# Two attention openings: three blocks of query parts stored before the first is read back, features in memory order, output weights loaded last

**Profile.** How to read it: one execution, slowest core, us unless ns; L and a number is a source line. 1 busy time by engine, 2 the same in 40 slices (tenths; PEclk the granted TensorE clock), 3 DMA queues, 4 the chain that set the end, 5 groups by cost and what they waited for, 6 DMA issues and landing times. The chain is left out here.

```text
span 1467.2 us, 26633 instructions
## 1 busy us (share of the span) xinstructions
PE 1245.0 (85%) x7248; PEld 916.4 (62%) x7249; DVE 989.6 (67%) x3809; ACT 717.5 (49%) x1325; POOL 529.5 (36%) x545
## 2 busy tenths in 40 slices
PE   5769999988347999999999522699999859999997
PEld 3434555548335888888888422345555458999996
DVE  6378888734685555555555253778887379999995
ACT  4448887854024333333333252588888644444442
POOL 5354344310142444444444331214443312323321
PEclk9979999995588999999999855699999979999998
DMA  7744674104812333323333287435431000000000
GB/s 217 164 155 114 167 179 101 38 1 165 301 37 55 52 51 51 50 49 51 50 50 50 39 197 175 116 80 119 98 86 29 1 1 16 19 15 19 15 19 19
DMA packets 101582, 117.80 MB, mean 80 GB/s; under 512 B 23492, under 2 KB 85868, under 8 KB 101100
## 3 DMA queue, kind: packets, MB, share of 16 engines
q1 hardware_dynamic: 84480, 96.07, 24.6%
q0 software_dynamic: 13824, 18.88, 7.9%
q10 hardware_dynamic: 3180, 1.68, 0.5%
HBM read 78.42 MB, written 37.39 MB: 79 GB/s over the span
## 5 line engine op out<-in xcount | busy, mean ns | idle before, releaser
L1105 DVE CUSTOM_DVE_ANT_0 a_PS<-a_PS,a_raw 128x154 f32<-128x154 f32 x1024 | 291.8, 350 | 71.7 <-PE a_PS L817 70.0
L1072 ACT ACTIVATE a_E<-a_PS 128x512 f32<-128x512 f32 x320 | 188.8, 592 | 48.5 <-PE a_PS L852 24.3
L817 PEld LDWEIGHTS a_PS<-a_K,a_QS 96*128 96x128 bf16 x1024 | 84.1, 103 | 149.1 <-DVE a_rmax L1105 84.0
L1701 POOL DMA_INDIRECT acc_dram<-e_y,e_row_out x72 | 114.0, 1583 | 168.3 <-DVE e_y L1835 159.6
L817 PE MATMUL a_PS<-a_K,a_QS 96*128 96x154 bf16 x1024 | 141.2, 245 | 25.7 <-DVE a_rmax L1105 25.1
L1105 DVE DVE_READ_ACCUMULATOR2_ANT a_rmax<- 128x1 f32 x1024 | 143.7, 140 | 0.0
L1763 PE MATMUL e_yp<-m_W,e_hidT 128*128 x576 | 136.4, 380 | 0.8 <-ACT e_hidT L1798 0.8
L1763 PEld LDWEIGHTS e_yp<-m_W,e_hidT 128*128 128x128 f32 x576 | 103.8, 190 | 12.4 <-issue 1.2
L1744 PE MATMUL e_h<-e_W1high,e_xgT 128*128 x288 | 109.1, 419 | 1.1 <-DVE e_xgT L1821 1.0
L1744 PE MATMUL e_h<-e_W2high,e_xgT 128*128 x288 | 102.5, 397 | 6.8 <-DVE e_W2low L1815 6.8
L1798 ACT ACTIVATE e_hidT<-e_ht 128x512 f32<-128x512 f32 x72 | 43.1, 599 | 128.6 <-PE e_ht L1754 128.6
(11 more groups left out here) (272 smaller groups left out, 2925.8 us busy)
## 6 DMA issues: line engine op xcount, KB each, us to landing
query_parts<-a_parts SPq DMA_DIRECT2D x96, 128.0 KB
a_QS<-query_parts SPq DMA_DIRECT2D x48, 192.0 KB, 3.0
a_QS<-query_parts SPq DMA_DIRECT2D x48, 128.0 KB, 3.0
a_raw<-in_mask SPq DMA_DIRECT2D x14, 308.0 KB, 4.4
X<-in_x SPq DMA_DIRECT2D x4, 1024.0 KB, 11.3
W<-in_w1T SPq DMA_DIRECT2D x8, 512.0 KB, 5.0
xn_dram<-r_xn SPq DMA_DIRECT2D x8, 512.0 KB, 3.0
m_W<-in_w2T SPq DMA_DIRECT2D x8, 512.0 KB, 10.2
```

Source lines behind the costliest of these rows:

```text
L817: mm = e.matmul(S1[:, v % 2, i * SK:(i + 1) * SK], QS[0:ROWS, k, h, t * P:(t + 1) * P], K[0:ROWS, b % 2, h, :], start=(i == 0), stop=True, ...
L1072: e.activation(E[:, g % 2, j + 1, :], S2[:, G % 3, :], ACT.Exp).then_inc(exp_done, 1)
L1105: mx = e.tensor_tensor_reduce(s, s, M1[:, k, t, :], 1.0, -3e38, ALU.add, ALU.max, rmax[:, k, t, h:h + 1])
L1701: e.indirect_dma_start(out=acc_dram, out_offset=bass.IndirectOffsetOnAxis(ap=row_out[:, k, :], axis=0), in_=y[:, k, :], in_offset=None, co ...
```

**Starting point.**

| what | value |
|---|---|
| median of 3 runs | 1474.92 us |
| profiled execution: its time, its span | 1468.99 us, 1467.2 us |
| first attention's opening, end of its last split part (GpSimd) | 101.15 us |
| second attention's opening, start to end of its last split part 1 (ScalarE) | 851.45 to 929.97 us |
| ScalarE idle before part 0 for a store to land, 20 to 115 us | 21.9 us in 5 waits (longest 10.5) |
| the same, 850 to 950 us | 22.8 us in 4 waits (longest 11.1) |
| read back of a first block, median issue to landing, 850 to 945 us | 7.9 us (768 KB), 10.3 us (512 KB), 11.5 us (256 KB) |
| a block's mask for the first pass, 308 KB, median issue to landing | 4.4 us |

**Computes.**

```python
x = x + L0_xattn(layernorm(x), ctx, ctx, mask0, w_q, b_q, w_k, b_k, w_v, b_v, w_o, b_o)  # x: 4 x 1024 x 256, ctx: 4 x 154 x 256
x = x + L0_ffn(layernorm(x), ...)              # mixture of 8 experts, top 2
x = x + L1_xattn(layernorm(x), ctx, ctx, mask1, wo_w, wo_b)   # no query, key or value projection
x = x + L1_ffn(layernorm(x), ...)              # FP4-quantised linear layers
# both attentions: 16 heads of 16 features, softmax over 154 keys
Q = (query @ w_q.T + b_q).reshape(B, Sq, 16, 16).transpose(0, 2, 1, 3)      # L0; in L1, Q is the normed x itself
```

**Patch.** The issuing order of the opening: three stores, then the two read backs, each with another store behind it; the mask of the second block's first pass moves from behind store 2 to behind store 4, the second mask from behind store 3 to behind store 5, and the output weights to the end. In a chunk of 128 partitions the features are ordered feature-major (16 features x 8 heads) rather than head-major, so that a store's rows follow one another in DRAM as its partitions do. In the first attention this is got by reordering the columns of the query weights once on VectorE, and the bias by its load; in the second, by a strided write of ScalarE's normalised block.

```diff
@@ make_queries
+    def order_weights(e):
+        e.wait_ge(w_loaded, 32)
+        for m in range(KC):
+            e.tensor_copy(wq[:, :, m * P:(m + 1) * P].rearrange("p c (d h) -> p c d h", d=DK),
+                          wq_in[:, :, m * P:(m + 1) * P].rearrange("p c (h d) -> p c d h", d=DK)).then_inc(w_ordered, 1)
     def store(e, n):
         e.wait_ge(part2, n + 1)
         for m in range(KC):
             for c in range(3):
-                e.dma_start(query_parts[n, c, :, m * 8:(m + 1) * 8, :].rearrange("d h t -> h d t"),
-                            parts[:, n % 2, c, m, :]).then_inc(stored[n % 2], 16)
+                e.dma_start(query_parts[n, c, :, m * HM:(m + 1) * HM, :], parts[:, n % 2, c, m, :]
+                            ).then_inc(stored[n % 2], 16)
@@ normalise
-            e.activation(xn[:, n % 2, t, :], X[:, T, :], ACT.Identity, bias=shift[:, T:T + 1],
+            normalised, x = xn[:, n % 2, t, :], X[:, T, :]
+            if not projected:
+                normalised = normalised.rearrange("p (c d h) -> p c h d", c=KC, d=DK)
+                x = x.rearrange("p (c h d) -> p c h d", c=KC, d=DK)
+            e.activation(normalised, x, ACT.Identity, bias=shift[:, T:T + 1],
@@ attention, SyncE's queue
-            q_store(e, 0)
+            for n in range(3):
+                q_store(e, n)
             q_wait_stored(e, 0)
             load_first_queries(e, 0)
-            q_store(e, 1)
+            q_store(e, 3)
             q_wait_stored(e, 1)
             load_first_queries(e, 1)
-            q_store(e, 2)
+            q_store(e, 4)
             load_mask1(e, 1, 1)
-            load_output_weights()
-            q_store(e, 3)
-            load_mask2(e, 0, 1)
             if with_keys:
                 store_values(e)
-            q_store(e, 4)
+            q_store(e, 5)
+            load_mask2(e, 0, 1)
             if with_keys:
                 e.wait_ge(v_clear, 3)
                 e.wait_ge(values_stored, 16 * 2 * B)
                 load_values(e, 0)
-            for n in range(5, NB):
+            for n in range(6, NB):
                 q_store(e, n)
+            load_output_weights()
@@ attention, VectorE
             q_norms(e, 0)
+            if projected:
+                q_order_weights(e)
```

More of the change, by code:

```diff
@@ L332, in make_queries @@
 def make_queries(nc, tag, at, parts_from, room, sb, sem, PS, X, stats, ident, query_parts, projected):
+    HM = P // DK
+    assert HM * KC == H
     free = [at]
@@ L347, in make_queries @@
     if projected:
-        xnT, wq = put("xnT", [P, 2, KC, BLK]), sb("wq", [P, KC, D])
+        xnT, wq, wq_in = put("xnT", [P, 2, KC, BLK]), sb("wq", [P, KC, D]), put("wq_in", [P, KC, D])
         bqs = sb("bq", [P, KC])
+        free[0] -= KC * D * 4
     free[0] = max(free[0], parts_from)
@@ L357, in make_queries @@
     (measured, w_loaded, xn_ready, tp_ready, xnT_ready, qp_ready, part0,
-     rest_ready, part1, part2) = (sem(n) for n in (
+     rest_ready, part1, part2, w_ordered) = (sem(n) for n in (
          "measured", "wq_loaded", "xn_ready", "tp_ready", "xnT_ready", "qp_ready", "part0", "rest_ready", "part1",
-         "part2"))
+         "part2", "wq_ordered"))
     stored = [sem(f"stored{k}") for k in range(2)]
     def load_weights(e, wqT, bq):
-        e.dma_start(wq[:], wqT.rearrange("(c p) t -> p c t", p=P)).then_inc(w_loaded, 16)
-        e.dma_start(bqs[:], bq).then_inc(w_loaded, 16)
+        e.dma_start(wq_in[:], wqT.rearrange("(c p) t -> p c t", p=P)).then_inc(w_loaded, 16)
+        e.dma_start(bqs[:], bq.rearrange("(h d) m -> d h m", d=DK)).then_inc(w_loaded, 16)
+    def order_weights(e):
[3 more added lines that the diff above has]
+                          wq_in[:, :, m * P:(m + 1) * P].rearrange("p c (h d) -> p c d h", d=DK)).then_inc(w_ordered, 1)
     def store(e, n):
@@ L416, in project @@
             if n == 0:
-                e.wait_ge(w_loaded, 32)
+                e.wait_ge(w_ordered, KC)
             e.wait_ge(xnT_ready, KC * (n + 1))
@@ L464, in third_part @@
                         ALU.subtract).then_inc(part2, 1)
-    return load_weights, store, wait_stored, measure, norms, normalise, turn, context, project, first_part, remainder, second_part, \
+    return load_weights, order_weights, store, wait_stored, measure, norms, normalise, turn, context, project, first_part, remainder, second_part, \
         third_part, wait_parts, ln_scalar, x_loaded, xnT_ready, rest_ready
@@ L517, in attention @@
         projected, with_keys = projection is not None, key_inputs is not None
-        (q_weights, q_store, q_wait_stored, q_measure, q_norms, q_normalise, q_turn, q_context, q_project, q_first_part,
+        (q_weights, q_order_weights, q_store, q_wait_stored, q_measure, q_norms, q_normalise, q_turn, q_context, q_project, q_first_part,
          q_remainder, q_second_part, q_third_part, q_wait_parts, q_ln_scalar, x_loaded, q_turned, q_rest) = make_queries(
```

**Forecast.** Both openings were taken as bound by a loop through DRAM, part 0 of block n waiting for block n - 2's store, queued behind read backs. Gains of 8 + 1 = 9 us of 1474.92 gave 1466 us, 8 times in 10 between 1458 and 1472.5.

**Effect.** New time over old: 0.9965, so close to no change.

The kernel with the change takes 1468.47 us (median of 19 runs), the kernel before 1473.88 us in the runs beside it: a ratio of 0.9965, 95% interval [0.9955, 0.9974], so by the ratio 5.2 us less. The profiled executions took 1465.71 us (span 1463.9) and 1468.99 us (span 1467.2).

A forecast was written before the change was run, and what follows sets the result against it.

The forecast's parts named there:

- store rows in order, which should spread over more engines: Second attention's opening: stores with rows in order use more engines, raising the expected gain from about 7 us to 8.
- 41% busy share of one store: Second attention: the store of block 0 takes 6.6 us and keeps the DMA engines only 41% busy.
- The exchange in the second attention: Second opening: stores go earlier; in return block 0's read back is issued near 881 us instead of 873.28, landing near 892.
- hardly move: Second opening: first passes, which started at 892.6 us, hardly move, as the read back lands near 892.
- VectorE's row maxima: Second opening: the maxima end near 898 us, and the remainder of block 4 can follow them.
- the remainder of block 4: Second opening, VectorE: held by a wait that ended at 905.06 us, it can follow maxima ending near 898, about 7 us.
- The waits for stores in this opening: Second opening, ScalarE: idle 10.56 and 11.05 us for stores 1 and 2; block 3 starts near 879.5, block 4's wait goes.
- a gain of 1 us: First attention's opening: most of the gain is given back through the later mask, leaving 1 us.
- block 1's mask behind store 4: First opening: issued near 79 us instead of 63.25, landing near 84.5; block 5's last part starts near 87, not 86.16.
- The strided write and the weights' reordering: Both are short and mostly beside the path; strided writes slowing ScalarE appear only in the 1482 us adverse case.

**Why the prediction was right, and where it was wrong.**

The prediction was 1466 us in a range from 1458 to 1472.5, faster by over 0.2% with a chance of 0.78; the time is 1468.47 us, and the kernel is 5.2 us faster (ratio 0.9965). The direction and the size came out, but largely for another part of the change than the one that was to bring it, and the size in part by luck: one term was too small and two were too large.

**The main cause is the order of the features on the partitions, not the order of the queue.** With the feature order alone, on the queue order of before, the kernel took 1462.67 us, 0.9920 of the kernel before; with the new queue order alone it took 1472.57 us, 1.0007. With both it is at 0.9965: on top of the feature order, the new queue order costs about 6 us. The prediction gave the feature order 1 us ("store rows in order, which should spread over more engines") and the queue order nearly all of the gain. The phrase named the right outcome, more engines; the size was the error. A store's outermost loop went from 8 steps to 16. With that, the first store of the second attention was done 5.6 us after its first issue instead of 6.6, the DMA engines' busy share while it ran by itself went from 0.53 to 0.70, and a store behind a read back had landed in 12.4 us instead of 14.3. With 16 heads x 8 features on the partitions, so 16 steps but rows scattered in DRAM as before, the kernel took 0.9932 and the first store again 5.6 us: it is the count of outer steps, not the neighbourhood of the rows.

The Trainium skill, page "DMA: Bandwidth & Descriptors", section "Why a DMA increments its semaphore by 16 and not by 1", states that a transfer runs on the largest number of engines up to 16 that divides the slowest dimension of both sides. By that rule, so an estimate, the old stores (128 partitions against 8 heads) had 8 engines and the new ones 16; the busy shares bear it out in direction, though not as a doubling. The count of packets fits it too: with the feature order there are 768 more in a launch for the same data, 8 for each of the 96 stores. I had the 41% busy share of one store in hand and did not ask what the same store would show in a mix with a read back.

The queue order did work in the second opening (the time from the start of the second attention to its first exponential), as far as single profiles show: alone it brought it from 99.1 to 94.1 us. But the feature order alone brought it to 94.1 as well, and both together to 94.2, so there the two gains do not add; and in the first opening the queue order alone cost 5.0 us, where the feature order alone gained 4.2.

**The exchange in the second attention was priced too kindly.** The prediction had the read back of block 0 issued near 881 us and landing near 892, so that the first passes over its scores, at 892.6 (892.82 in the trace), "hardly move", and expected 8 us. The read back was issued at 884.42, behind the third store, and the first passes began at 896.68 after TensorE had waited 11.86 us for it. VectorE's row maxima, forecast to end near 898, ended at 902.20, and the remainder of block 4 (what its first bfloat16 part leaves over) behind them started 3.6 us sooner than before, not 7; the opening became 4.9 us shorter. That the place of the third store is the cause is shown by the kernel that changes only this: with two stores ahead of the first read back it took 1455.95 us, 0.9893 of the kernel before, with the second opening at 88.2 us instead of 94.2 (its time holds a shorter first opening too). The waits for stores in this opening had gone as predicted, from 22.8 us to under 1 us; they were replaced by a wait for the read back, which gates the same VectorE queue.

**The first attention was forecast as a gain of 1 us; its opening (up to its first exponential) became 4.1 us longer in the profiles.** The wait was the predicted one, GpSimd held by block 1's mask behind store 4, but its size was off: the mask, forecast to be issued near 79 us and to land near 84.5, was issued at 85.00 and landed at 90.0, and the last part of block 5 started at 92.38 instead of the predicted 87. The mask was late because store 4 was, and store 4 because TensorE waited 12.59 us for the late read back before it could project block 4; the prediction had not carried the read back's delay on to store 4. With the mask's load moved ahead of the stores the first exponential came at 104.8 us instead of 111.5, and the kernel took 0.9945 of the time before, an interval that overlaps the change's; with the mask left where it is and two stores ahead, the first exponential came at 101.9. The change restricted to the first attention is worth nothing in the time (0.9999), the change restricted to the second is worth as much as all of it (0.9965).

**The strided write and the weights' reordering** were called short and beside the path. ScalarE's strided write takes 5.06 us for the first eight tiles of the second opening instead of 4.04, and 2.64 us for the next four instead of 2.07; block 0's first store was issued 1.6 us later. What that is worth in the time is not shown: the layout without this cost took 0.9932, that with it 0.9920. The Trainium skill, page "SBUF — State Buffer", section "Door 1: The DMA port swizzle", says that accesses which cross to a new 16-byte line pay a penalty; the trace agrees for writes 32 bytes apart (2.64 us), and writes in runs of 8 values took the old 2.06 us. The reordering takes VectorE 0.68 us at 13.45 us and shows no cost: the first store of the launch was issued between 35.59 and 36.41 us in the six profiles with reordered weights, at 35.63, 36.22 and 36.59 in the three without.

What stays open: the sum of the openings' changes in the one pair of profiles is 0.8 us, the time over 19 runs says 5.2. The profiled execution of the kernel before was 4.9 us below its median and that of the changed kernel 2.8 us, and stages that the change does not touch vary with the granted clock (the routing stage from 46.6 to 52.8 us among nine profiles), so the difference can't be booked stage by stage. The output weights, moved to the end of the queue, were not moved alone; before, issuing them took 6.18 us of the queue in the first opening and 4.42 in the second.

**What to carry to other kernels.**

Look at the outermost count of each side of a transfer before its order in a queue: a store of 128 partitions whose DRAM side began with 8 steps kept the DMA engines half busy (0.53), and laying the partitions out so that it begins with 16 gave 0.8% of a whole kernel. When stores are moved ahead of a read back, price the wait that the read back's users get, not only the waits of the stores' users; with the feature order, two stores ahead took 0.9893 of the time before and three 0.9965. That any new order beats the old queue with the feature order (0.9920 [0.9892, 0.9948]) is not shown: the interval of two ahead, [0.9871, 0.9915], overlaps it. A delay goes on through whatever stands behind it: the late read back held store 4 and with it a small load, the mask, for which GpSimd then waited 8.85 us.

**What the runs showed of the hardware that was not expected.**

Eight or sixteen outer steps of the same 128 KB transfer made a busy share of 0.53 or of 0.65 to 0.70 while a store ran by itself, and a rate of 178 or of 180 to 197 GB/s; the clearer effect was in the mix with a read back, 149 against 172 and 173 GB/s. The rate of a store alone was therefore a poor guide to its cost.

The granted clock of TensorE was 0.50 (1.2 GHz) through the whole second opening in eight of the nine profiles (0.52 on the mean in the other), and rose to full (2.4 GHz) only once the body had begun. The length of the body, from the first exponential to the next stage, went with the clock in its first 10 us: 236.1 to 236.3 us where that was on the mean 0.82 to 0.85 (four kernels, that before among them), 237.8 to 238.3 where it was 0.55 to 0.59 (three, the changed one among them), and 239.2 where it was 0.50 (two, the new queue order alone and the 16 heads x 8). That is up to 3 us between kernels whose bodies do the same work. A shorter opening does not decide it: the change in the second attention alone and the change with the mask moved had openings of 94.2 and 93.8 us and bodies of 236.2 and 236.1. What does is not shown.
